# A decoder layer with a routed feed-forward on one core: the drain of the attention pipeline is put in a new order on all engines

## The chip, the cores and the metric

One core of a Trainium2 chip runs the whole kernel. Its engines are TensorE (PE, with PEld for its weight loads), VectorE (DVE), ScalarE (ACT), GpSimd (POOL) and SyncE (SP, here only a queue that issues DMAs). The metric is the device time of one execution in microseconds (us), as the median of several runs.

## The reference, cut to what matters

The layer has three parts, each followed by a residual sum and a layer norm over 32 sequences of 128 tokens with 128 channels:

```
x = layernorm(x + state_space_block(x))          # here z-gate times a precomputed factor, then W_out
q, k, v = x@WQ.T, ctx@WK.T, ctx@WV.T             # 8 heads of 16
scores  = q @ k.T / sqrt(16)
attn    = softmax(scores, axis=heads)            # over the 8 heads, not over the keys
x = layernorm(x + (attn @ v) @ WO.T)
logits  = (x @ w_red) @ normalized(wg).T         # 8 experts
idx, score = argmax(softmax(logits)), its value
x = layernorm(x + score * (gelu(x @ w1[idx] + b1[idx]) @ w2[idx] + b2[idx]))
```

Each token goes to one expert only, so the kernel sorts tokens by expert and runs the feed-forward on tiles of 128 tokens of one expert.

## The kernel before, in words

The 4096 tokens are worked on as 8 units of 4 sequences (512 tokens). `unit(a)` on each engine is one turn of a software pipeline that holds several units at once: it mixes unit a+2, scores unit a+1, finishes the attention of unit a, and routes units a-1 and a-2. Each engine has its own program, written out by hand, and waits on semaphores for the others. The order in each program is fixed; an engine that waits holds up everything behind it.

For one unit, the attention runs in 4 blocks j. DVE takes the maximum over heads (`maximum`, L926), and subtracts it (`shift`, L932). ACT takes the exponential (`exps`, L651). PE sums over heads (`head_sum`, L434). DVE takes the reciprocal (`inverse`, L942). POOL multiplies (`normalize`, L1247; the very last block is multiplied by DVE in `last_weights`, L948). PE makes the context (`context`, L447). A head sum may start only when the reciprocal before it is done, since both use one PSUM buffer. After four blocks ACT copies the context (`copy_context`, L715), PE projects it (`project`, L459), and DVE adds the residual and makes statistics (`ln2`, L981 to L917). POOL raises the variance to the power -0.5 (`ln2_power`, L1277 to L1281). ACT normalizes (`normed_x2`, L727), PE turns it (`turn_x2`, L470), ACT copies (`copy_x2T`, L736), PE makes the logits (`route_logits`, L479).

Routing then goes: DVE `best_logit` (L990 to L993), POOL `ranks` (L1287), DVE `best_rank` (L999), POOL `onehots` (L1296, L1300), PE `positions` (L494 to L499), DVE `count` and `own_positions` (L1005 to L1013), ACT `route_exp` (L743, or a tanh for the last unit, L745), DVE `gate_score` (L1020 to L1026), POOL `places` and `scatter` (L1317: four indirect DMAs that write the unit's rows into `expert_lists` in DRAM).

The expert part has 39 tiles. A tile table says at which row of the lists a tile begins and which expert it has. The table is made in three pieces by DVE: tiles 0 to 12 after units 0 to 4 (`first_table`, L1071 to L1053), tiles 13 to 24 and tiles 25 to 38 after all units (`middle_counts`, `middle_table`, `last_counts`, `last_table`). `middle_counts` also says where the lists end (`pads_at`, L1088). SP reads the table (`place`, L266), fetches the tile's rows (`rows`, L272) and its first weights and biases, 322 KB (`weights`, L278), into 6 slots. Ahead of tile 12's weights SP waits for `pads_at` and writes three pads of 65 KB (`pads`, L282 and L283). Ahead of tile 13's rows it waits until every scatter has landed.

For a tile t, PE turns the rows (`turn_rows`, L517), ACT copies them (`copy_rows`, L782), PE makes the hidden layer (`hidden`, L528), ACT applies gelu (L790), DVE adds the second bias (`with_bias`, L1151), PE makes the second product (`second`, L543) and DVE the residual (`residual`, L1160 to L1164). After tile 5 and each later group DVE works out the inverse root (`inverse_root`, L1173 to L1184, 12 operations in a chain). ACT normalizes (L800) and POOL stores with an indirect DMA (L1347). `second(t)` waits until `residual(t-2)` is done.

The "drain" is what stands in each program after the last `unit(6)`: the end of unit 7's attention, the routing of units 5, 6 and 7, and the tile loop `for t in range(2, NT + 2)` with the routing of the last unit written in at given t. The names in the diff use z = UN - 1 = 7.

## Time and profile before

| | |
|---|---|
| median of 3 runs | 310.88 us (310.78 to 311.73) |
| the profiled execution | 311.95 us, of which the span of its instructions is 310.1 us |
| busy in the span | PE 86%, DVE 76%, POOL 62%, ACT 58% |
| loads of weights for the expert tiles | 39 of 322 KB, 3.7 us from issue to landing |
| loads of rows for the expert tiles | 39 of 65 KB, 2.7 us from issue to landing |
| TensorE's clock over the span | 0.958 of full speed on average |

Times in the profile count from the start of the span. A row of a timeline gives the start, the duration from the first start to the last end, engine, line, operation, the tiles written and read with their shapes, the number of instructions, and in brackets how long the engine had idled before, and for whom.

### The profile page before, as it was taken

To read this page: it belongs to the slowest core of one execution; us is meant where nothing else is said; L and a number is where in the kernel's file an instruction comes from. 1 tells how busy PE (TensorE), PEld (TensorE's weight loads), DVE (VectorE), ACT (ScalarE), POOL (GpSimd) and SP (SyncE) were. 2 spreads that over 40 slices of the span, in tenths; PEclk is the share of its full clock that TensorE was granted. 3 is DMA by queue.
4 is the path that set the end of the run, shared out by engine and by line. 5 is a ranking of instruction groups with operands and counts; after the bars stand their busy time and mean duration, and the time that the engine had idled before them with its cause. 6 is when DMAs were issued, how large, how long until landed. Compare 5 with 4: busy or idle time off the path is not lost.

```text
span 310.1 us, 7671 instructions
## 1 busy us (share of the span) xinstructions
PE 265.6 (86%) x2452; PEld 221.8 (72%) x2452; DVE 236.6 (76%) x693; ACT 180.5 (58%) x448; POOL 192.7 (62%) x198
## 2 busy tenths in 40 slices
PE   4998859999999999999999968769877998999700
PEld 3453546878888788887888858669776888998700
DVE  4995088899899999999999895465876864768840
ACT  4654745284566746666465624447547757798810
POOL 4306953765848798997989877554416433364671
PEclk9999998999999999999999996979999999999975
DMA  5970020020201802010000011847437778887110
GB/s 166 353 300 34 2 68 0 3 70 0 70 2 38 320 21 78 26 36 25 13 11 28 2 34 47 223 121 192 136 106 206 206 199 228 269 245 217 39 32 1
DMA packets 20791, 32.31 MB, mean 104 GB/s; under 512 B 3758, under 2 KB 10242, under 8 KB 20624
## 3 DMA queue, kind: packets, MB, share of 16 engines
q1 hardware_dynamic: 17984, 27.40, 29.5%
q0 software_dynamic: 2400, 4.30, 4.0%
q8 instruction: 21, 0.34, 0.5%
q14 instruction: 18, 0.15, 0.2%
q10 hardware_dynamic: 368, 0.11, 0.2%
HBM read 26.97 MB, written 5.28 MB: 104 GB/s over the span
## 4 chain that ended last, share of the span: by engine, by line
PE 53%; DVE 19%; issue 7%; POOL 6%; ACT 5%; SPq 4%; DMA 3%; POOLq 1%; ACTq 0%
PE ps L434 17%; PE ps L543 6%; PE ps L528 5%; PE ps L423 5%; PE ps L376 4%; PE ps L447 4%; PE ps L398 3%; DMA late<-in_w1b 3%; POOL E L1247 2%; DVE E L932 2%; PE ps L479 2%; POOL expert_lists L1317 2%; DVE rsd L1160 2%; DVE late L878 2%; DVE mx L926 1%
## 5 line engine op out<-in xcount | busy, mean ns | idle before, releaser
L1247 POOL TENSOR_TENSOR E<-E,re 128x1024 f32<-128x1024 f32 x31 | 73.4, 2367 | 24.2 <-DVE re L942 23.7
L434 PE MATMUL ps<-E,cst 128*128 128x128 f32 x512 | 67.9, 287 | 7.5 <-DVE re L942 3.9
L434 PEld LDWEIGHTS ps<-E,cst 128*128 128x128 f32 x512 | 61.8, 198 | 15.8 <-ACT E L651 9.5
L1347 POOL DMA_INDIRECT out<-ot,xr x39 | 38.6, 990 | 39.3 <-ACT ot L800 32.5
L543 PE MATMUL ps<-sz,late 128*128 x312 | 43.6, 284 | 7.0 <-DVE rsd L1160 5.9
L528 PE MATMUL ps<-xrT,late 128*128 128x128 f32 x312 | 43.2, 282 | 4.0 <-DMA late<-in_w1b 2.6
L543 PEld LDWEIGHTS ps<-sz,late 128*128 128x128 f32 x312 | 38.7, 195 | 9.6 <-issue 9.6
L790 ACT ACTIVATE late<-ps,late 128x128 f32<-128x128 f32 x156 | 44.4, 380 | 0.0
L528 PEld LDWEIGHTS ps<-xrT,late 128*128 128x128 f32 x312 | 38.6, 195 | 6.1 <-DMA late<-in_w1b 5.9
L1317 POOL DMA_INDIRECT expert_lists<-x,idx x32 | 32.1, 1003 | 16.5 <-issue 8.7
L926 DVE TENSOR_REDUCE mx<-ps 128x128 f32<-128x1024 f32 x32 | 38.6, 1206 | 4.9 <-PE ps L423 3.9
L651 ACT ACTIVATE E<-E 128x1024 f32<-128x1024 f32 x32 | 33.7, 1053 | 14.0 <-DVE E L932 13.8
L932 DVE TENSOR_TENSOR E<-ps,mx 128x1024 f32<-128x1024 f32 x32 | 38.4, 1220 | 0.7
L942 DVE RECIPROCAL re<-ps 128x128 f32<-128x128 f32 x32 | 30.5, 952 | 5.9 <-PE ps L434 5.7
L782 ACT ACTIVATE xrT<-ps 128x128 f32<-128x128 f32 x39 | 10.9, 279 | 29.0 <-PE ps L517 28.5
L1151 DVE SCALAR_TENSOR_TENSOR xb<-late,xr 128x128 f32<-128x128 f32 x39 | 13.7, 350 | 17.8 <-PE ps L528 17.7
L1257 POOL TENSOR_TENSOR sz<-sz,yd 128x512 f32<-128x512 f32 x12 | 14.9, 1275 | 11.9 <-DVE sz L958 11.9
L447 PE MATMUL ps<-E,vbd 128*32 128x128 f32 x512 | 21.1, 283 | 0.5 <-POOL E L1247 0.4
L800 ACT ACTIVATE ot<-rsd,nb,rs 128x128 f32<-128x128 f32 x39 | 17.9, 514 | 3.9 <-DVE nb L1184 3.9
L423 PE MATMUL ps<-qbd,kt 32*128 32x256 f32 x256 | 19.3, 417 | 0.0
L344 PE MATMUL ps<-E,wz 128*128 128x512 f32 x32 | 17.2, 662 | 0.3 <-DMA E<-in_x_t 0.3
L447 PEld LDWEIGHTS ps<-E,vbd 128*32 128x32 f32 x512 | 12.2, 110 | 6.3 <-issue 3.2
(188 smaller groups left out, 425.2 us busy)
## 6 DMA issues: line engine op xcount, KB each, us to landing
late<-in_w1b SPq DMA_DIRECT2D x39, 322.0 KB, 3.7
xr<-expert_lists SPq DMA_DIRECT2D x39, 65.0 KB, 2.7
E<-in_x_t SPq DMA_DIRECT2D x8, 256.0 KB, 6.6
qbd<-in_ctx_t SPq DMA_DIRECT2D x8, 256.0 KB, 6.7
xk<-in_x_tok SPq DMA_DIRECT2D x8, 256.0 KB, 3.2
ct_in<-in_ctx_t SPq DMA_DIRECT2D x8, 256.0 KB, 3.1
sz<-in_w SPq DMA_DIRECT2D x1, 2048.0 KB, 9.7
out<-ot,xr POOLq DMA_INDIRECT x39, 3.1
```

The lines of the kernel that those rows point to most:

```text
L423: last = mm(pair[:, g * HV:(g + 1) * HV, j % 2, :], kt[rows, u, j * P:(j + 1) * P], qbd[rows, u % NB, :, j, :], start=True, stop=True, til ...
L434: last = mm(SM, ident, E[:, j, h, :], start=(h == 0), stop=(h == H - 1))
L447: last = mm(CT[pair * 2 * DH:(pair + 1) * 2 * DH, j * P:(j + 1) * P], vbd[:, u % 2, j, at:at + 2 * DH], E[:, j, 2 * pair + odd, :], start= ...
L528: last = mm(ps[:, t % 2, c * P:(c + 1) * P], w1t[:, t % NX, c * P:(c + 1) * P], xrT[:, t % NQ, :], start=True, stop=True)
L543: last = mm(ps[:, 3 + t % 2, 0:P], hT[:, t % GT, c * P:(c + 1) * P], w2s[:, bass.ds(e * FF + c * P, P)], start=(c == 0), stop=(c == FC - 1))
L651: A(E[:, j, :, :], E[:, j, :, :], ACT.Exp).then_inc(S["exp_ready"], 1)
L790: last = A(hT[:, t % GT, c * P:(c + 1) * P], ps[:, t % 2, c * P:(c + 1) * P], ACT.Gelu, bias=w1t[:, t % NX, FF + c:FF + c + 1])
L926: link(V.tensor_reduce(mx[:, j % 2, :], pair[:, :, j % 2, :].rearrange("p h q -> p q h"), AX.X, ALU.max))
L932: V.tensor_tensor(E[:, j, :, :], pair[:, :, j % 2, :], mx[:, j % 2, :].unsqueeze(1).to_broadcast([P, H, P]), ALU.subtract).then_inc(S["shi ...
L1247: G.tensor_tensor(E[:, j, :, :], E[:, j, :, :], re[:, j % 2, :].unsqueeze(1).to_broadcast([P, H, P]), ALU.mult).then_inc(S["attn_ready"], 1)
L1317: G.indirect_dma_start(out=lists, out_offset=bass.IndirectOffsetOnAxis(ap=idx[:, u % 2, t:t + 1], axis=0), in_=x2[:, u % 2, t, :], in_offs ...
L1347: G.indirect_dma_start(out=out, out_offset=bass.IndirectOffsetOnAxis(ap=xr[:, t % NR, P + 1:ROW].bitcast(U32), axis=0), in_=ot[:, t % NO, ...
```

## The change: what it does

No operation is changed in what it computes, and the number of tiles is the same. The order in the drain is changed, and one function form: the score of unit 6 is now made with the tanh form too, which before only unit 7 had: the gelu table is now loaded ahead of it.

- DVE: `shift(7,3)` leaves the end of `unit(6)` and comes after `inverse(7,1)`, which now stands ahead of `first_table` with it. `ln2(6)` comes after `inverse(7,2)`, `best_rank(5)` ahead of it. The routing of unit 6 moves into the tile loop (t = 2 to 4), and that of unit 7 moves from t = 5, 6 to t = 6, 7, 8. `middle_counts` moves from t = 7 to t = 9, the other table pieces by one to three turns.
- ACT: `variance_x2(6)` and `exps(7,3)` leave `unit(6)`. The gelu table is loaded right after `exps(7,3)`. `copy_rows(1)` and `gelu(0)` stand ahead of `copy_context(7)`. `normed_x2(7)`, `copy_x2T(7)`, `route_exp(7)` each move one turn later.
- POOL: `ln2_power(6)` moves behind `normalize(7,2)`, `ln2_power(7)` ahead of `onehots(6)`.
- PE: `turn_rows(0)` ahead of `positions(5)`. `turn_x2(6)` behind `project(7)`. `route_logits(6)` and `positions(6)` into the tile loop. `turn_x2(7)`, `route_logits(7)`, `positions(7)` and `counts` move to t = 5, 6, 8, 9 from 4, 5, 6, 7.
- SP: the table entry, rows and weights of a tile are issued together, tile by tile, for tiles 0 to 12; before, 5 entries and 5 loads of rows ran ahead.

```diff
 @block.sync
-            sp.wait_ge(S["table_ready"], 1)
-            for t in range(AHEAD):
-                place(t)
             for n, q in enumerate(rows_out):
                 sp.wait_ge(q, 16 * ((SOON + 1) // 2))
-            for t in range(AHEAD):
+            sp.wait_ge(S["table_ready"], 1)
+            for t in range(FULL1):
+                place(t)
                 rows(t)
-            sp.wait_ge(S["pad_ready"], 1)
-            for t in range(FULL1):
                 if t == FULL1 - 1:
+                    sp.wait_ge(S["pad_ready"], 1)
                     sp.wait_ge(S["pads_at"], 1)
                     for e in range(3):
                         pads(e)
                 weights(t)
-                if t + AHEAD < FULL1:
-                    place(t + AHEAD)
-                    rows(t + AHEAD)
 @block.tensor
-            positions(z - 2)
             head_sum(z, 3)
             turn_rows(0)
+            positions(z - 2)
             context(z, 2)
-            turn_x2(z - 1)
             hidden(0)
             turn_rows(1)
-            route_logits(z - 1)
             context(z, 3)
             hidden(1)
             turn_rows(2)
             project(z)
-            positions(z - 1)
+            turn_x2(z - 1)
             for t in range(2, NT + 2):
                 second(t - 2)
                 hidden(t)
                 turn_rows(t + 1)
+                if t == 2:
+                    route_logits(z - 1)
                 if t == 4:
+                    positions(z - 1)
+                if t == 5:
                     turn_x2(z)
-                if t == 5:
+                if t == 6:
                     route_logits(z)
-                if t == 6:
+                if t == 8:
                     positions(z)
-                if t == 7:
+                if t == 9:
                     counts(1, UN)
 @block.scalar
             z = UN - 1
             route_exp(z - 2)
-            normed_x2(z - 1)
-            copy_x2T(z - 1)
+            exps(z, 3)
+            nc.scalar.preload_act_table_set("gelu_and_others")
+            variance_x2(z - 1)
             copy_rows(0)
             copy_rows(1)
-            route_exp(z - 1)
+            normed_x2(z - 1)
+            gelu(0)
             copy_context(z)
-            nc.scalar.preload_act_table_set("gelu_and_others")
             copy_rows(2)
-            gelu(0)
             gelu(1)
+            copy_x2T(z - 1)
             for t in range(2, max(OUT_STEP) + 1):
                 copy_rows(t + 1)
                 gelu(t)
                 if t == 2:
+                    route_exp(z - 1)
+                if t == 3:
                     normed_x2(z)
-                if t == 4:
+                if t == 5:
                     copy_x2T(z)
-                if t == 6:
+                if t == 7:
                     route_exp(z)
 @block.vector
             z = UN - 1
+            inverse(z, 1)
+            shift(z, 3)
             first_table()
-            inverse(z, 1)
-            ln2(z - 1)
             best_rank(z - 2)
             inverse(z, 2)
-            own_positions(z - 2)
-            count(z - 2)
+            ln2(z - 1)
             inverse(z, 3)
             last_weights()
+            count(z - 2)
+            own_positions(z - 2)
             gate_score(z - 2)
-            best_logit(z - 1)
             with_bias(0)
-            best_rank(z - 1)
-            gate_score(z - 1)
             with_bias(1)
-            count(z - 1)
             ln2(z)
-            own_positions(z - 1)
             for t in range(2, NT + 2):
                 with_bias(t)
                 residual(t - 2)
...
-                if t == 5:
+                if t == 6:
                     best_logit(z)
+                if t == 7:
                     best_rank(z)
-                if t == 6:
+                if t == 8:
                     count(z)
                     own_positions(z)
                     gate_score(z)
-                if t == 7:
+                if t == 9:
                     middle_counts()
-                if t == 8:
+                if t == 10:
                     middle_table()
...
 @block.gpsimd
             z = UN - 1
             normalize(z, 2)
+            ln2_power(z - 1)
             places(z - 2)
             scatter(z - 2, 0)
             scatter(z - 2, 1)
             ranks(z - 1)
+            ln2_power(z)
             onehots(z - 1)
-            ln2_power(z)
```

## Rows read from the trace of the kernel before

**Rows 1.** Timeline of the queue of SP around tiles 12 to 14.
```profile
225.37 2.57 SPq L283 DMA_DIRECT2D expert_lists<-pad  x3
...
228.19 0.35 SPq L278 DMA_DIRECT2D late<-in_w1b  x1
...
230.79 0.35 SPq L272 DMA_DIRECT2D xr<-expert_lists  x1
```

**Rows 2.** Timeline of PE: hidden layers of tile 14 and of two tiles without waits.
```profile
237.85 1.16 PE L528 MATMUL ps<-xrT,late 128*128 128x128 f32 x8 [0.77 <-DMA late<-in_w1b]
...
270.08 1.06 PE L528 MATMUL ps<-xrT,late 128*128 128x128 f32 x8
...
271.97 1.06 PE L528 MATMUL ps<-xrT,late 128*128 128x128 f32 x8
```

**Rows 3.** Timeline of DVE: end of unit(6), table, reciprocals.
```profile
181.08 2.35 DVE L932 TENSOR_TENSOR E<-ps,mx 128x1024 f32<-128x1024 f32 x2
...
183.91 0.16 DVE L1073 TENSOR_TENSOR_SCAN cn<-cn 1x8 f32<-1x8 f32 x1
...
185.78 0.14 DVE L1053 COPY tb<-tb 1x1 f32<-1x1 f32 x1
...
185.85 0.96 DVE L942 RECIPROCAL re<-ps 128x128 f32<-128x128 f32 x1
```

**Rows 4.** Timeline of PE: head sums 2 and 3 of unit 7, first second product.
```profile
186.96 3.75 PE L434 MATMUL ps<-E,cst 128*128 128x128 f32 x16 [3.85 <-DVE re L942]
...
191.86 2.12 PE L434 MATMUL ps<-E,cst 128*128 128x128 f32 x16
...
204.62 1.15 PE L543 MATMUL ps<-sz,late 128*128 x8 [0.76 <-issue]
```

**Rows 5.** Timelines of POOL and SP: block 1's product, first five loads of rows.
```profile
186.89 2.35 POOL L1247 TENSOR_TENSOR E<-E,re 128x1024 f32<-128x1024 f32 x1 [2.20 <-DVE re L942]
...
189.39 3.09 SPq L272 DMA_DIRECT2D xr<-expert_lists  x5
```

**Rows 6.** Timelines of POOL and DVE early in the kernel, side by side.
```profile
22.64 2.51 POOL L1257 TENSOR_TENSOR sz<-sz,yd 128x512 f32<-128x512 f32 x2 [11.94 <-DVE sz L958]
...
22.83 1.10 DVE L895 TENSOR_SCALAR g<-wgs,g 8x16 f32<-8x16 f32 x1
...
24.05 1.18 DVE L898 CAST before<-cst 128x128 bf16<-128x128 f32 x1
```

**Rows 7.** Busy time by stretches: start:end, length, PE busy, granted clock, DMA.
```profile
185.30:192.15 6.85, 5.19 (x40) 0.51 0.14 32
...
205.80:209.20 3.40, 3.40 (x18) 0.51 0.00 0
...
224.30:226.50 2.20, 0.02 (x2) 1.00 0.19 61
...
226.30:229.70 3.40, 2.99 (x24) 1.00 0.39 87
```

**Rows 8.** Timeline of ACT: x2's normalization, context copy, gelu of two tiles.
```profile
191.39 1.63 ACT L727 ACTIVATE x<-xs,nb,rs 128x128 f32<-128x128 f32 x4
...
199.13 0.58 ACT L715 ACTIVATE ctT<-ps 128x512 f32<-128x512 f32 x1
...
201.20 2.17 ACT L790 ACTIVATE late<-ps,late 128x128 f32<-128x128 f32 x8
```

**Rows 9.** Timeline of DVE: residual 5, inverse root of tiles 0 to 5, lists' ends.
```profile
220.61 0.34 DVE L1160 SCALAR_TENSOR_TENSOR rsd<-ps,xr,xb 128x128 f32<-128x128 f32 x1
...
224.20 0.17 DVE L1184 SCALAR_TENSOR_TENSOR nb<-mv,rs 128x6 f32<-128x6 f32 x1
...
224.47 0.15 DVE L1088 TENSOR_TENSOR pad_at<-eoff,cn 1x8 int32<-1x8 f32 x1
```

**Rows 10.** Timelines of PE and POOL: positions and scatters of unit 7.
```profile
217.38 0.19 PE L494 MATMUL ps<-base_b,ones_b 128*128 128x32 bf16 x1
...
224.76 0.96 POOL L1317 DMA_INDIRECT expert_lists<-x,idx  x1 [0.30 <-issue]
```

More of the change, by code:

```diff
@@ L455, in project @@
                     pe.wait_ge(S["ctx_copied"], u + 1)
-                    at_least(pe, S["diff_ready"], u)
+                    at_least(pe, S["diff_ready"], min(u, UN - 2))
+                    at_least(pe, S["ln2_sum"], u)
                     pe.wait_ge(S["qbd_ready"], min(u + 3, UN))
@@ L476, in route_logits @@
                     pe.wait_ge(S["x2T_copied"], u + 1)
-                    pe.wait_ge(S["ln2_sum"], u + 1)
+                    pe.wait_ge(S["ln2_sum"], u + 1 if u < UN - 2 else UN)
+                    at_least(pe, S["diff_ready"], u)
                     for t in range(UB):
@@ L741, in route_exp @@
                     act.wait_ge(S["diff_ready"], u + 1)
-                    if u < UN - 1:
+                    if u < UN - 2:
                         A(er[:, :, :], df[:, :, :], ACT.Exp).then_inc(S["gate_exp"], 1)
@@ L767, in unit @@
                 exps(a + 1, 2)
-                variance_x2(a)
-                exps(a + 1, 3)
+                if a < UN - 2:
+                    variance_x2(a)
+                    exps(a + 1, 3)
             for u in range(UN - 2):
@@ L1018, in gate_score @@
                     dve.wait_ge(S["gate_exp"], u + 1)
-                    if u < UN - 1:
+                    if u < UN - 2:
                         link(V.tensor_reduce(r4[:, 4, :], er[:, :, :], AX.X, ALU.add))
@@ L1140, in unit @@
                 shift(a + 1, 2)
-                shift(a + 1, 3)
+                if a < UN - 2:
+                    shift(a + 1, 3)
             for a in range(-2, UN - 1):
@@ L1209, in _ @@
                 if t == 2:
+                    best_logit(z - 1)
+                    best_rank(z - 1)
+                if t == 3:
+                    count(z - 1)
+                    gate_score(z - 1)
+                if t == 4:
+                    own_positions(z - 1)
+                if t == 5:
                     first_taken()
-                if t == 5:
+                if t == 6:
                     best_logit(z)
+                if t == 7:
                     best_rank(z)
-                if t == 6:
+                if t == 8:
                     count(z)
@@ L1217, in _ @@
                     gate_score(z)
-                if t == 7:
+                if t == 9:
                     middle_counts()
-                if t == 8:
+                if t == 10:
                     middle_table()
-                if t == 13:
+                if t == 15:
                     middle_taken()
-                if t == 14:
+                if t == 16:
                     last_counts()
-                if t == 15:
+                if t == 17:
                     last_table()
@@ L1338, in unit @@
                 onehots(a - 1)
-                ln2_power(a)
+                if a < UN - 2:
+                    ln2_power(a)
             for a in range(-2, UN - 1):
```

## The prediction

> **What bounds the kernel now.** I read the page first: PE is busy 86% of the span, all others less. A sum of busy time says little here, as the change touches only the stretch from 181 us to about 235 us. So I read the chain of waits from its end. From the end back to tile 15 it runs through PE, the loads of weights and DVE's inverse roots, none of which the change touches. The reader is to see in the queue of SP that around tiles 12 to 14 it has no gap: three pads, the weights of tile 12, a fourth pad, the rows of tile 13, each 1.1 us or so behind the other, its own issue time [rows 1]. PE waits for its weights behind it [rows 2]. So the end follows the issue of tile 13's rows, 230.79 us, and what sets it: the lists' ends, which DVE gives at 224.47 + 0.15 = 224.62 us [rows 9]. From there SP needs 6.17 us to tile 13's rows. The last scatter of unit 7 must also have landed. It is issued at 224.76 us [rows 10]; a scatter lands some 2.5 us later, so it has 2 us to spare today. After tile 14 I take the remaining time as fixed. The question is what the change does to 224.62.
>
> **The change, part by part.** I walk both sides in two stretches, up to PE's first second product, `second(0)`, and from there to the lists' ends. Before they are 204.62 us [rows 4] and 224.62 - 204.62 = 20.0 us.
>
> *Stretch 1, the reciprocal ahead of the table.* DVE ends the two last `shift` of `unit(6)` at 181.08 + 2.35 = 183.43 us [rows 3]. One of them moves away (2.35 / 2 = 1.17), so `inverse(7,1)` runs from 182.25 to 183.2 us instead of 185.85 to 186.81 [rows 3]. `head_sum(7,2)` on PE, which idled 3.85 us for it and then ran 3.75 us at half clock [rows 4, 7], starts at 183.5 and takes 2.05 us (its neighbour took 2.12 [rows 4]). It is done at 185.6 instead of 190.7 us: 5.1 us gained at this point. `shift(7,3)` then ends at 184.35 us.
>
> *What the table now meets.* POOL is free at 186.89 - 2.20 = 184.69 us [rows 5] and has its reciprocal. So `normalize(7,1)` runs from 184.75 to 187.1 us, beside the table, which starts at 184.3. Before, the product came after the table. This matters: early in the kernel a TENSOR_SCALAR on 8x16 elements took 1.10 us and a CAST 1.18 us when POOL ran the two products of 1.25 us each (22.64 to 25.15), and both DVE operations ended just when one of them did [rows 6]. The table is a chain of such small operations, of 0.14 to 0.35 us each when nothing holds them (0.16 and 0.14 in [rows 3]). I take it that DVE stops at its fourth operation until 187.1 us. From that operation, L1073 at 183.91, to the table's last at 185.92 it is 2.0 us [rows 3]. Table ready at 187.1 + 2.0 = 189.1 us, against 186.9 with no hold (185.92 + 0.95). Bounds of this term: 0 and 2.3 us. I take 2.2, the rows being so plain.
> The Trainium skill, page "SBUF — State Buffer", section "Who interferes with whom", says that the two engines share one pair of ports by a lock held for a whole instruction, and that DVE operations with two SBUF inputs need it too. The trace agrees for two forms, 1.10 and 1.18 us [rows 6]; by the page the hold begins at L1073, the scan, and by rows alone at the next TENSOR_SCALAR, 0.2 us later, so 2.2 or 2.0.
>
> *Head sum 3.* It needs `inverse(7,2)`, which now stands behind the table: 189.2 to 190.15 us. PE is idle from 185.6 to 190.3 but for `context(7,1)`, 0.65 us. An idle of 3.85 us was followed by 6.85 us at a granted 0.51 [rows 7]. An idle of 2.20 us between busy stretches was not followed by a fall: 1.00 before and after [rows 7]. Here are 1.6 and 2.4 us with 0.65 between, nearer to the first. I take the low clock: 3.75 us, `head_sum(7,3)` ends at 194.05 us; at full clock it would be 192.35. Before it ended at 191.86 + 2.12 = 193.98 [rows 4]. All of the 5.1 us is gone at this point.
> The Trainium skill, page "TensorE: Matmul & The Clock Gate", section "HAM oscillation — how this bites in real kernels", says that a kernel whose bursts of matmuls are shorter than its waits runs each burst at the low clock. The first idle row agrees, the second doesn't; by the page the sum is the one I take, by the second row it is 1.7 us less.
>
> *To second(0).* SP: table at 189.1, one entry of the table instead of five ahead of the first rows (five took from 185.9 to 189.39 [rows 5], 0.7 each), rows(0) at 189.9, weights(0) at 190.5 us, landed at 194.2. They are no bound. From `head_sum(7,3)` on the chain is: `turn_rows(0)`, `positions(5)`, `context(7,2)` 1.05 us (0.5 more at low clock); `hidden(0)` 0.95; turn and copy of tile 1's rows 0.45; `normed_x2(6)` 1.65; `gelu(0)` 1.05 (half of 2.17); context copy 0.6 [rows 8]; hand-over 0.15. Sum 5.9 + 0.5, so `project(7)` starts at 200.45 us. Then `project(7)` 0.9 and `turn_x2(6)` 0.45 us, and nothing to wait for: `second(0)` at 201.8 us or, if the clock comes back earlier, 200.0. Before, `positions(6)` stood here, which waited for `onehots(6)` and left 0.76 us of idle behind it [rows 4]; now it comes later. I take 201.4 us: 3.2 us earlier than 204.62. The bounds are 198.2 (no hold, full clock) and 202.5.
>
> *Stretch 2, from second(0) to the lists' ends.* Before: residual 5 at 220.61, that is 16.0 us after `second(0)` [rows 4, 9]; its statistics and the inverse root to 224.37, count and ends to 224.62. After: the routing pieces lie in other turns, but their PE work is the same. A free turn of the tile loop is 271.97 - 270.08 = 1.9 us [rows 2]. Turns to residual 5: 2.85 (with the logits of unit 6), 2.0, 2.35 (`positions(6)`), 2.8 (`hidden(5)` waits for its rows' copy behind `normed_x2(7)`), 2.8 (logits of unit 7), 2.0, and 0.15 to the residual: 14.95 us. That is 1.05 less than before, where 1.6 us of low clock lay in it (205.80 to 209.20 [rows 7]). Then residual, statistics and inverse root, 220.61 to 224.37 = 3.75 us [rows 9]: 18.7. Now `best_rank(7)` stands behind this, which before was done ahead of it; 0.2, `onehots(7)` 0.6 on POOL: `positions(7)` on PE at 19.5, for which PE has waited since 16.8. Before, they ran at 217.38 without such a wait [rows 10]. Then the first `second` behind it (7) at 20.4, `hidden(9)` to 22.35, residual 7 to 23.2, statistics and two small operations 0.75: the lists' ends at 23.95, if the clock stays. PE's 2.7 us idle with positions and 0.6 behind it looks like the one before 205.8 us, so I add half of the 0.9 us that a slow `hidden(9)` costs: 24.4. Bounds 23.95 to 24.85. So this stretch grows by 4.4 us, 3.8 of it the two turns by which `middle_counts` moves.
>
> *Sum.* 201.4 + 24.4 = 225.8, against 224.62: +1.2. SP's 6.17 us and all behind it go with it. The last scatter is issued some 26.4 us after `second(0)`, 227.8, lands at 230.3 us, and tile 13's rows wait at least until 231.0; the other path gives 232.0, so it doesn't bind. Later pieces of the table (two turns later) come long before tile 25's rows are fetched. What the extra idle ahead of tile 12 does to the clock is hidden: `hidden(14)` waits for weights anyway [rows 2]. I round to +1.1 us. The profiled execution took 311.95 us, 1.07 above the median, so it would become 313.05; on the median's footing 310.88 + 1.1 = 312.0 us.
>
> **The rivals.**
> 1. *No hold of the table by POOL.* For it: in the attention loop DVE and POOL work side by side, and a product takes the same 2.35 us [rows 5]. Against: those DVE operations read PSUM, and the two early ones were held [rows 6]. `head_sum(7,3)` then ends at 190.0 us at full clock, `second(0)` at 198.2, the ends at 222.2 to 223.0. The scatter would bind at 228.3 to 229.2: -2.1 us, 308.8. This is the case on the other side. It decides where `second(0)` comes before 200.0 us, as 200.2 + 24.4 = 224.6.
> 2. *Hold, but the clock is back early.* `second(0)` at 200.0, ends at 224.3: -0.3 (-0.9 to +0.6), 310.6 us. For it: the 2.20 us row. Against: the 3.85 us row.
> 3. *The end hangs on the tile stream, not on SP.* If PE made up the later issue, 3.2 us of earlier `second(0)` would stay: 307.7. Against: SP's gapless queue [rows 1].
> 4. *More is lost between tiles 8 and 14.* PE waits 2.7 us for positions and some 3 us for tile 12's weights; if both bring the low clock and DVE's residuals come so late that the weights of tiles 14 and on wait for them, it is +3, 313.9. For it: PE has little slack in these turns.
> 5. *The tanh form or the early gelu table costs by itself.* Unit 6's score then takes five operations on DVE, 1.2 instead of 0.4 us, in a turn where DVE has slack; counted above as nothing. If it delays its turn: +0.8, inside the forecast's range.
>
> **How the numbers follow.** Forecast (hold, low clock; +0.4 to +2.2): 0.42. Rival 1: 0.15. Rival 2: 0.25. Rival 3: 0.08. Rival 4: 0.10. A 0.3% change, 0.93 us, is about what a measurement can tell from none. Faster by more: 0.02 + 0.13 + 0.04 + 0.08 = 0.27. Slower by more: 0.32 + 0.10 = 0.42. Within: 0.08 + 0.02 + 0.21 = 0.31. The range reaches from just below rival 1 to rival 4: 308.3 to 314.0. The forecast's own range is 311.3 to 313.1.
>
> **What would show it.** In the profile after: the table's chain of small operations has a hole of 2.2 us that ends with POOL's product at about 187.1; if it is gapless, rival 1 holds. `head_sum(7,3)` takes 3.7 us and not 2.1. `second(0)` starts at 201.4. PE idles 2.7 us ahead of `positions(7)`, right behind an inverse root on DVE. The ends come 24.4 us after `second(0)`, tile 13's rows at 231.9 us, and from there all is as before, shifted. It is wrong if the shift at tile 13 and at the end differ by over 1 us.

## The result, and the profile after

Timed in turns on the same chip, the changed kernel took 313.98 us (median of 13 runs, 311.97 to 315.83) and the kernel before 311.73 us (13 runs, 309.43 to 313.91). The ratio is 1.0078, with a 95% interval of 1.0048 to 1.0109: it is slower by 0.78%, about 2.3 us. The prediction said slower by 1.1 us (312.0 us). The sign was right; the size is over twice what was predicted, and that is the miss that this section and the experiments have to explain. The 312.0 us stood on a median of 310.88 us for the kernel before, from three runs; with 13 runs that median is 311.73, so 0.85 of the 2.0 us between 312.0 and 313.98 belong to the kernel before and not to the change. The ratios and their intervals leave out executions over 1.5% above the fastest of the same kernel, and the one execution that was profiled in experiment 2 (312.81 us) is one of these.

The profiled execution took 313.98 us, of which the span is 312.2 us. The first lines of the page of the kernel after:

```profile
span 312.2 us, 7681 instructions
PE 265.8 (85%) x2452; PEld 223.7 (72%) x2452; DVE 238.8 (77%) x696; ACT 180.3 (58%) x448; POOL 192.5 (62%) x198
```

The sums of busy time say nothing new. The places to read are those that the prediction walked. First the stretch from the last `shift` of unit 6 to `second(0)`, in the timeline of the kernel after, PE, DVE and POOL in order of time (start, duration, engine, line, operation, tiles, count, in brackets the idle time before it and whom it waited for):

```profile
183.47 2.05 PE L429 MATMUL ps<-E,cst 128*128 128x128 f32 x16 [0.34 <-ACT E L650]
184.36 2.69 DVE L1036 TENSOR_SCALAR cni<-cn 1x8 int32<-1x8 f32 x1
184.66 2.36 POOL L1256 TENSOR_TENSOR E<-E,re 128x1024 f32<-128x1024 f32 x1
187.09 0.16 DVE L1037 CAST cn<-cni 1x8 f32<-1x8 int32 x1
187.07 0.64 PE L442 MATMUL ps<-E,vbd 128*32 128x128 f32 x16 [1.55 <-POOL E L1256]
189.04 0.14 DVE L1056 COPY tb<-tb 1x1 f32<-1x1 f32 x1
189.21 0.94 DVE L945 RECIPROCAL re<-ps 128x128 f32<-128x128 f32 x1
190.29 3.38 PE L429 MATMUL ps<-E,cst 128*128 128x128 f32 x16 [2.57 <-DVE re L945]
193.96 0.69 PE L442 MATMUL ps<-E,vbd 128*32 128x128 f32 x16
196.37 0.33 PE L514 MATMUL ps<-cst,xr 128*128 128x128 f32 x1 [0.64 <-DMA xr<-expert_lists]
200.29 1.16 PE L455 MATMUL ps<-wqkvo,ctT 128*128 128x128 f32 x8 [1.74 <-ACT ctT L714]
201.72 1.06 PE L540 MATMUL ps<-sz,late 128*128 x8
```

The reader is to see one small row with a large number. The table's second operation, a TENSOR_SCALAR on 1x8 elements, takes 2.69 us; the row of the same engine behind it, a CAST of the same size, takes 0.16. It ends at 187.05, when POOL's product ends (187.02). The whole table takes 5.0 us by it (184.18 to 189.18), where it took 2.57 in the kernel before (183.35 to 185.92). It is ready at 189.18 us, where the prediction had 189.1. The reciprocal for `head_sum(7,3)` stands behind the table, so this head sum starts at 190.29 (predicted 190.3), at the low clock. It took 3.38 us, where the two head sums of [rows 4] took 3.75 and 2.12. `second(0)`, the last row, comes at 201.72 us (predicted 201.4).

Then the stretch from `positions(7)` to the rows of tile 13, in the same view of the same kernel:

```profile
219.83 0.17 DVE L1188 SCALAR_TENSOR_TENSOR nb<-mv,rs 128x6 f32<-128x6 f32 x1
219.91 0.18 DVE L1002 TENSOR_REDUCE r<-rk 128x4 f32<-128x32 f32 x1
220.90 0.19 PE L491 MATMUL ps<-base_b,ones_b 128*128 128x32 bf16 x1 [2.52 <-POOL oh L1309]
221.91 2.07 PE L540 MATMUL ps<-sz,late 128*128 x8 [0.71 <-issue]
223.77 1.56 PE L525 MATMUL ps<-xrT,late 128*128 128x128 f32 x8
226.61 0.15 DVE L1091 TENSOR_TENSOR pad_at<-eoff,cn 1x8 int32<-1x8 f32 x1
227.48 0.96 POOL L1326 DMA_INDIRECT expert_lists<-x,idx  x1 [0.30 <-issue]
227.59 2.56 SPq L283 DMA_DIRECT2D expert_lists<-pad  x3
230.39 0.35 SPq L278 DMA_DIRECT2D late<-in_w1b  x1
231.51 0.33 SPq L283 DMA_DIRECT2D expert_lists<-pad  x1
233.03 0.35 SPq L272 DMA_DIRECT2D xr<-expert_lists  x1
```

`best_rank(7)` (L1002, 219.91) stands right behind the last operation of the inverse root (219.83), and PE idles 2.52 us for what follows from it, as predicted. What was not predicted in its size is in the next two rows. `second(7)` takes 2.07 and `hidden(9)` 1.56 us, where they take 1.14 and 1.06 at full clock (experiment 7). The ends (226.61 + 0.15 = 226.76) come 25.04 us after `second(0)`, not 24.4. SP then needs 6.27 us to the rows of tile 13, gapless as in [rows 1]. They are issued at 233.03 instead of 230.79 us (+2.24), and the span ends 2.1 us later (312.2 against 310.1). The granted clock of three stretches of the kernel after (window, its length, busy time and count of PE, PEld, DVE, ACT, POOL, then PE's clock, DMA share and GB/s):

```profile
190.20:193.70 3.50, 3.41 (x18) 3.38 (x19) 1.90 (x10) 0.30 (x1) 3.38 (x2) 0.57 0.44 117
221.40:224.80 3.40, 2.89 (x13) 2.90 (x14) 1.21 (x7) 0.00 (x0) 1.39 (x3) 0.50 0.02 5
235.10:241.90 6.80, 6.02 (x27) 5.73 (x28) 2.52 (x11) 3.39 (x12) 3.31 (x4) 0.50 0.79 224
```

The second is the one that the prediction had charged at half. Of the two levels (1.2 and 2.4 GHz) PE had the lower for 3.4 us there, right behind an idle of 2.52 us, a few products, and an idle of 0.71 us. The last stretch, 6.8 us long, follows the wait of 3.54 us for tile 12's weights.

### The profile page after: what moved, and what is told of

Its sections match the earlier page's. It is cut to its first block, busy times and chain, and to the rows that moved or that the text cites. A ratio compares the mean times of both kernels' runs of the same rounds, so it can differ in the third digit from the quotient of the medians.

```text
span 312.2 us, 7681 instructions
## 1 busy us (share of the span) xinstructions
PE 265.8 (85%) x2452; PEld 223.7 (72%) x2452; DVE 238.8 (77%) x696; ACT 180.3 (58%) x448; POOL 192.5 (62%) x198
## 4 chain that ended last, share of the span: by engine, by line
PE 56%; DVE 17%; issue 6%; ACT 6%; POOL 5%; DMA 4%; SPq 3%; POOLq 1%; ACTq 0%
PE ps L429 15%; PE ps L540 8%; PE ps L525 7%; PE ps L418 4%; PE ps L371 4%; PE ps L442 3%; PE ps L393 3%; POOL E L1256 2%; DMA xr<-expert_lists 2%; PE ps L476 2%; PE ps L455 2%; DVE late L881 2%; DVE E L935 2%; DVE mx L929 1%; PE ps L402 1%
## 5 line engine op out<-in xcount | busy, mean ns | idle before, releaser
L540 PE MATMUL ps<-sz,late 128*128 x312 | 45.5, 292 | 4.1 <-DVE rsd L1164 2.9
L540 PEld LDWEIGHTS ps<-sz,late 128*128 128x128 f32 x312 | 40.3, 202 | 6.1 <-issue 5.6
L525 PEld LDWEIGHTS ps<-xrT,late 128*128 128x128 f32 x312 | 39.5, 198 | 6.3 <-DMA late<-in_w1b 5.8
L418 PE MATMUL ps<-qbd,kt 32*128 32x256 f32 x256 | 18.3, 400 | 0.0
```

Source lines behind the costliest of these rows:

```text
L418: last = mm(pair[:, g * HV:(g + 1) * HV, j % 2, :], kt[rows, u, j * P:(j + 1) * P], qbd[rows, u % NB, :, j, :], start=True, stop=True, til ...
L525: last = mm(ps[:, t % 2, c * P:(c + 1) * P], w1t[:, t % NX, c * P:(c + 1) * P], xrT[:, t % NQ, :], start=True, stop=True)
L540: last = mm(ps[:, 3 + t % 2, 0:P], hT[:, t % GT, c * P:(c + 1) * P], w2s[:, bass.ds(e * FF + c * P, P)], start=(c == 0), stop=(c == FC - 1))
```

## The experiments

The start of the drain differs by up to 1 us from run to run, by work long before the change. So places are compared within a run, or after taking off the offset of one row that no edit touches (`df` of unit 5 on DVE, at 179.75 us in the kernel after). Where a place is given "in the frame of after", this is done. One execution of each kernel is profiled, and places differ between executions even so: the kernels of experiments 3 and 7 have the same order as the kernel after up to `second(0)`, and have it at 201.0 and 200.9 us in the frame of after, not at 201.72.

**1. POOL's product held back until the table is done.** This asks whether POOL is what stretches the table's operation.

```
                 if real(u) and (u, j) != (UN - 1, UB - 1):
+                    if (u, j) == (UN - 1, 1):
+                        pool.wait_ge(S["table_ready"], 1)
                     pool.wait_ge(S["recip_ready"], UB * u + j + 1)
```

> Edit on the kernel after: POOL's product of unit 7's block 1 waits for the first tile table, so that it no longer runs beside it; nothing else. Theory A (POOL's product holds DVE's small table operations, as in the kernel after, where the table's first TENSOR_SCALAR took 2.69 us and the table was ready at 189.2 us): that operation falls to 0.16 us or so (up to some 0.5 beside a scatter's issue), the table is ready at 186.7 to 187.0 us, the product then runs 187.0 to 189.3. Rival B (the hold comes from something else in DVE, such as the reciprocal or shift ahead of it): the operation still takes over 2 us and the table is ready at 189.2. On the total: context 1 comes 2.2 us later but head sum 3 can start at 189.4 instead of 190.3, so -0.9 to +0.5 us against the kernel after.

Measured: 313.39 us (one execution). The timeline of DVE in this kernel, the same two operations as above:

```profile
185.22 0.16 DVE L1036 TENSOR_SCALAR cni<-cn 1x8 int32<-1x8 f32 x1
187.42 0.14 DVE L1056 COPY tb<-tb 1x1 f32<-1x1 f32 x1
```

The operation that took 2.69 us beside POOL takes 0.16 without it. The table is ready at 186.7 us in the frame of after, 2.5 us sooner. That POOL's product holds it is shown, not only argued; in the kernels of experiments 3, 7 and 8, which keep the order of the kernel after here, the operation takes 2.68 to 2.70 us again. Nothing is won by it in this kernel: the product now runs after the table, `context(7,1)` stands ahead of `head_sum(7,3)` on PE and waited 3.66 us for it, and `second(0)` comes at 201.6 in the same frame (201.7 in after).

**2. The table ahead of the reciprocal again.**

```
+            first_table()
             inverse(z, 1)
             shift(z, 3)
-            first_table()
             best_rank(z - 2)
```

> Edit on the kernel after: the tile table stands ahead of inverse(7,1) and shift(7,3) instead of behind them; the rest of the new order stays. Theory A (the collision with POOL's product and the low clock that follows it make stretch 1 late): table ready at 184.9 to 185.2 us, no operation of it over 0.5 us; inverse(7,1) ends at 185.8; head sum 3 starts near 189.1 and ends at 191.2 at full clock or 192.8 at the low one; second(0) at 199.3 to 200.8 (201.7 in the kernel after), and the lists' ends, tile 13's rows and the end of the span each 1 to 2.4 us earlier than in the kernel after: 311.6 to 313.0 us, about the kernel before. Rival B (stretch 1 is bound by something else, such as the rows' landing): second(0) stays within 0.5 us of 201.7 and the time within 0.5 us of the kernel after.

Measured: 310.91 us (10 runs, 308.02 to 313.41), ratio to the kernel before 0.9946 (0.9912 to 0.9981). Two rows of PE and one of SP's queue in this kernel's timeline:

```profile
191.23 2.02 PE L429 MATMUL ps<-E,cst 128*128 128x128 f32 x16 [0.57 <-DVE re L945]
200.44 1.06 PE L540 MATMUL ps<-sz,late 128*128 x8
231.65 0.35 SPq L272 DMA_DIRECT2D xr<-expert_lists  x1
```

The table (ready at 185.69) is now made before POOL has its reciprocal. `head_sum(7,2)` waits for it and pays (3.35 us after 2.63 us of idle), but `head_sum(7,3)` is at full clock again, and `second(0)` comes at 199.5 us in the frame of after: 2.3 us sooner than there, 1.4 to 1.6 us sooner than in experiments 3 and 7. Head sum 3 ends 1.4 us sooner (192.3 against 193.7 us); most of the rest is the 0.64 us for which PE waited for tile 1's rows in the kernel after and does not wait here. Tile 13's rows follow (230.7 in that frame, 2.4 sooner). So the reciprocal in front of the table, which looked like 5.1 us of gain at its own place, cost the kernel 1.4 to 2.4 us at these places. By the ratios (0.9946 against 1.0078) it cost 1.3%, some 4 us, but their intervals leave anything from 2 to 6 us. With this one edit taken back, what is left of the change is a small gain over the kernel before, 0.2 to 0.9%. Where this gain arises is not shown: in the execution that was profiled tile 13's rows come at 230.7 us, as in the kernel before (230.8).

**3. The last unit's routing one turn sooner**, ahead of the inverse root of tiles 0 to 5.

```
-                if t == 8:
+                if t == 7:
                     positions(z)
-                if t == 9:
+                if t == 8:
                     counts(1, UN)
...
                 if t == 6:
                     best_logit(z)
-                if t == 7:
                     best_rank(z)
-                if t == 8:
+                if t == 7:
                     count(z)
...
-                if t == 9:
+                if t == 8:
                     middle_counts()
```

> Edit on the kernel after: best_rank(7) stands directly behind best_logit(7) at t = 6, ahead of the inverse root; count, own_positions and gate_score of unit 7 at t = 7, positions(7) on PE at t = 7, counts and middle_counts at t = 8, middle_table at t = 9, each one turn earlier. Stretch 1 is the same. Theory A (in stretch 2 best_rank(7) waits behind the inverse root, PE waits for it with the tile stream and then runs at the low clock, and SP's queue then sets the end): PE's idle ahead of positions(7), 2.5 us, falls under 0.3; the lists' ends come 21 to 21.8 us behind second(0) instead of 25.0, tile 13's rows at 229.2 to 230.5 instead of 233.0, and the time is 2.4 to 3.6 us less than the kernel after, 310.4 to 311.6, the same as the kernel before or up to 1 us less. Rival B (the end follows the tile stream's PE work, not tile 13's rows): the rows come 3 us earlier but the end moves by under 1 us. Rival C (the lists' ends are bound by the scatters or by positions at the new place): the rows move by under 1.5 us.

Measured: 312.34 us (10 runs, 311.81 to 316.46), ratio 1.0012 (0.9977 to 1.0046). In the frame of after the ends came 4.1 us sooner (`pad_at` at 222.40 us in its own trace), yet tile 13's rows only 1.3 us sooner (231.59). What SP waited for there (us in total, times, longest):

```profile
SPq L300 <- DMA expert_lists<-x,idx: 2.9, 1, 2.9
```

The gain was lost on SP's queue, in this wait for the last scatter, which landed 5.0 us after its issue; the last scatter landed after 2.5 us in the kernel before and 3.3 in the kernel after. The prediction had called the scatter "2 us to spare"; with the ends earlier it becomes the bound.

**4. Both edits.**

> Both edits of the two runs before: table ahead of inverse(7,1), unit 7's routing one turn sooner with best_rank(7) ahead of the inverse root. Theory A (two separate losses on one chain): the gains add, second(0) at 199.3 to 200.8, tile 13's rows at 227.5 to 229, time 4 to 5.5 us under the kernel after: 308.5 to 310 us, 0.5 to 1% faster than the kernel before. Rival B (beyond some point the tile stream, at 1.9 us a turn, or the loads take over as the bound): under 1 us better than the better one of the two edits alone.

Measured: 310.72 us (9 runs, 308.55 to 312.57), ratio 0.9953 (0.9913 to 0.9993): no more than edit 2 alone. The timeline of this kernel from the last scatter on:

```profile
224.78 0.96 POOL L1325 DMA_INDIRECT expert_lists<-x,idx  x1 [0.30 <-issue]
225.04 0.35 SPq L278 DMA_DIRECT2D late<-in_w1b  x1
226.16 0.33 SPq L283 DMA_DIRECT2D expert_lists<-pad  x1
230.75 0.35 SPq L272 DMA_DIRECT2D xr<-expert_lists  x1
```

and what SP waited for from 218 to 232 us in the same kernel (us in total, times, longest):

```profile
SPq L293 <- DVE pad_at L1091: 4.2, 1, 4.2
SPq L300 <- DMA expert_lists<-x,idx: 3.2, 1, 3.2
```

The last of the four scatters, with its time to landing:

```profile
expert_lists<-x,idx POOLq DMA_INDIRECT x1, 5.1
```

Between the fourth pad and the rows there are now 4.6 us instead of 1.5. SP waits 3.2 us for a scatter, and the trace gives 5.1 us from issue to landing for the last of the four, 2.5 for their median. In this kernel the weights of tile 12 are issued 0.26 us behind the last scatter; in the kernel after it was 2.9 us behind.

**5 and 6. The inverse root behind the routing, or behind the counts.** The root of tiles 0 to 5 is a chain of 12 operations, 2.4 us, in front of `count(7)` on DVE. It is taken out of `residual(5)` and put behind `gate_score(7)` in turn 7 (run 5), or behind `middle_counts` in turn 8 (run 6). Both start from run 4.

```
                     if t == tiles[-1]:
                         link(last)
-                        inverse_root(tiles[0] % NO, q + 1)
+                        if tiles[0] > 0:
+                            inverse_root(tiles[0] % NO, q + 1)
...
                     gate_score(z)
+                    inverse_root(0, 2 * GT)
```

> Edit on the kernel with both earlier edits: the inverse root of tiles 0 to 5 moves from inside residual(5) to behind gate_score(7), in the same turn t = 7. In that kernel the last scatter of unit 7 took 5.1 us to land instead of 2.5, issued at 224.78, just ahead of tile 12's weights at 225.04, and SP waited 3.2 us for it ahead of tile 13's rows (230.75 us). Theory A (the scatter is the bound there, and its late landing comes from the weights' packets in front of its own): the scatters are issued some 2.7 us sooner, the last at 222.1, land within 2.3 to 2.8 us, SP's wait is gone, tile 13's rows are issued 1.5 us behind the last pad, at 227.5 to 228, and the time falls by 2.5 to 3.2 us against the kernel with both edits, to 307.5 to 308.2 on its footing. Rival B (a later part of the drain takes over as the bound, for instance the loads of weights or the stream at 1.9 us a turn): rows of tile 13 come at 227.7 but the end moves by less than 1.5 us. Rival C (the landing takes 5 us for another reason): the last scatter takes 5 us again and the rows come at 228.0 or later, behind a wait.

> Edit on the kernel with both earlier edits: the inverse root of tiles 0 to 5 moves behind middle_counts, turn t = 8. Theory A: besides the sooner scatters the lists' ends come 1 to 1.5 us sooner than in the kernel with both edits, 219.8 to 220.3 us instead of 221.4, so tile 13's rows at 226.3 to 227.2 and the time 3.3 to 4.2 us under the kernel with both edits. Rival B (the loads or the tile stream are the bound by now): the same time as with the root in turn 7.

Measured: 308.81 us (6 runs, 307.58 to 309.17) for run 5, ratio 0.9906 (0.9878 to 0.9935); 308.95 us (6 runs, 307.48 to 309.73) for run 6, ratio 0.9906 (0.987 to 0.9941). Both beat the kernel before by 0.9%. The timeline of run 5, the same four rows as in run 4:

```profile
221.88 0.96 POOL L1327 DMA_INDIRECT expert_lists<-x,idx  x1 [0.30 <-issue]
224.62 0.35 SPq L278 DMA_DIRECT2D late<-in_w1b  x1
225.74 0.33 SPq L283 DMA_DIRECT2D expert_lists<-pad  x1
227.24 0.35 SPq L272 DMA_DIRECT2D xr<-expert_lists  x1
```

In the frame of after the last scatter is issued 1.9 us sooner and the weights 0.6 us later than in run 4, so that the scatter is now 2.7 us ahead of them. It lands in 3.4 us, SP does not wait for it, and the rows follow the last pad by 1.5 us: they come 2.5 us sooner than in run 4, as theory A said. The time came down by less than its 2.5 to 3.2 us: the ratios, 0.9953 and 0.9906, lie 0.5% or 1.5 us apart, and their intervals overlap. Run 5's span, 305.8 us, is that of the fastest of its six runs. In run 6 the ends came 1.1 us sooner still in the frame of after (219.9 against 221.1) and the rows 0.9 us sooner (226.6 against 227.5), and PE waited 1.6 us for a residual that stood behind the late root. The medians, 308.81 and 308.95, show no gain of the one over the other; with six runs each and a spread of 2 us, a few tenths would not be seen.

**7. A fill on PE ahead of `positions(7)`**, 20 products that nobody reads, to keep the clock up.

```
                 if t == 8:
+                    for _ in range(20):
+                        mm(W0[:, 2 * P:3 * P], ident, ident, start=True, stop=True)
                     positions(z)
```

> Edit on the kernel after: 20 products of 128 columns, whose results nobody reads, stand on PE ahead of positions(7), where PE idles 2.5 us. They add to the computation and change none of its results. Theory A (the low clock behind that idle lengthens second(7) and hidden(9) and so the lists' ends): PE is busy through the stretch, the granted clock stays at full, second(7) and hidden(9) take 1.15 and 1.06 us instead of 2.07 and 1.56, and the lists' ends come 1.0 to 1.6 us sooner behind second(0) (23.5 to 24.0 instead of 25.0 us), the time 1.0 to 1.6 us less than the kernel after. Rival B (the clock falls anyway, or the fill itself delays positions): the ends stay at 24.7 or more behind second(0).

Measured: 314.11 us (8 runs, 312.46 to 316.19), ratio 1.0078 (1.0043 to 1.0113), the same as the kernel after. The rows of PE in this kernel that answer to the slow ones above, and the first one behind the wait for weights:

```profile
221.85 1.14 PE L540 MATMUL ps<-sz,late 128*128 x8
222.83 1.06 PE L525 MATMUL ps<-xrT,late 128*128 128x128 f32 x8
233.11 2.08 PE L525 MATMUL ps<-xrT,late 128*128 128x128 f32 x8 [4.32 <-DMA late<-in_w1b]
```

The clock stayed up: 1.14 and 1.06 us for 2.07 and 1.56. From the start of `positions(7)` to the ends it took 225.30 - 221.70 = 3.6 us, against 226.76 - 220.90 = 5.86. So the low clock and the 0.71 us of issue are worth 2.26 us in this stretch. But the fill ran on too long: counted from `second(0)` (200.67 us here), the positions started at 21.0 us and not at 19.18, which takes 1.85 of the 2.26 away, and the ends came 24.6 us after `second(0)`, not 25.04: later than theory A's 23.5 to 24.0. On SP the weights of tile 12 took 1.01 us to issue and the rows of tile 13 waited 0.4 us for a scatter, so that even the 0.4 us was gone there. The price of the low clock and the issue behind it was measured, and this fill doesn't buy it back.

**8. SP's old order**: five tiles' rows ahead of the first weights.

```
-            for t in range(FULL1):
+            for t in range(AHEAD):
                 place(t)
                 rows(t)
+            for t in range(FULL1):
...
                 weights(t)
+                if t + AHEAD < FULL1:
+                    place(t + AHEAD)
+                    rows(t + AHEAD)
```

> Edit on the kernel after: SP reads five entries and issues five loads of rows ahead of the first weights, as in the kernel before; the waits for scatters stay ahead of the table. Theory A (SP's tile-by-tile order is not what costs): table ready at 189.2, rows(0) at 190.3 and the next four spaced by 1 us, so PE's wait of 0.64 us for tile 1's rows goes, but weights(0) come at 195.0 us and hidden(0) waits until 198.7 instead of 194.6: head for second(0) 3 to 4 us later, at 205 to 206, and the time 3 to 4 us more than the kernel after. So the new order of SP is worth that much in the kernel after. Rival B (weights are not waited for): second(0) within 1 us of 201.7.

Measured: 317.90 us (one execution; the slowest of the 13 of the kernel after took 315.83). SP and PE in this kernel's timeline:

```profile
189.94 5.22 SPq L272 DMA_DIRECT2D xr<-expert_lists  x5
195.43 0.33 SPq L278 DMA_DIRECT2D late<-in_w1b  x1
198.54 2.08 PE L529 MATMUL ps<-xrT,late 128*128 128x128 f32 x8 [4.21 <-DMA late<-in_w1b]
```

The first weights go out at 195.43, and `hidden(0)` waits 4.21 us for them. `second(0)` comes at 205.85 us, 4.4 later in the frame of after, and tile 13's rows at 237.44, 4.7 later. With a table that is late, the new order on SP is worth some 4 us. In the kernel after, this part of the change is good.

**9. Tile 12's weights behind the scatters' landing**, from run 4. It asks whether the weights are what made the last scatter late.

```
                     for e in range(3):
                         pads(e)
-                weights(t)
-            pads(3)
-
-            for n, q in enumerate(rows_out):
-                sp.wait_ge(q, 16 * (UN // 2 + n // UB))
+                    pads(3)
+                    for n, q in enumerate(rows_out):
+                        sp.wait_ge(q, 16 * (UN // 2 + n // UB))
+                weights(t)
```

> The kernel with both edits (table ahead of the reciprocal, routing one turn sooner), and SP issues tile 12's 322 KB of weights behind the fourth pad and behind its wait for unit 7's scatters, instead of ahead of both. Theory A: the weights, issued 0.26 us behind the last scatter, are what made it land 5.1 us after its issue. Then it lands some 2.5 us after issue, SP's wait for it is under 2 us, and tile 13's rows are issued some 4 us behind the last scatter instead of 5.97, whatever the weights' lateness costs PE. Rival B: the late landing comes from the scatters themselves or from the pads that run beside them; then it still lands about 5 us after its issue, and tile 13's rows come 6.5 us or more behind the last scatter.

Measured: 310.40 us (one execution). The last scatter with its time to landing, then the weights of tile 12 and the rows of tile 13 in this kernel:

```profile
expert_lists<-x,idx POOLq DMA_INDIRECT x1, 3.2
228.68 0.35 SPq L278 DMA_DIRECT2D late<-in_w1b  x1
229.80 0.35 SPq L272 DMA_DIRECT2D xr<-expert_lists  x1
```

The last of the four scatters now lands 3.2 us after its issue, not 5.1; SP waits 1.9 us for scatters instead of 3.2; tile 13's rows (229.80 us) come 4.7 us behind the last scatter (225.12) instead of 6.0. So in this comparison, of one execution each, the weights' transfer issued right behind the scatter made it 1.9 us late. The other kernels fit. The last scatter took 5.1 and 5.0 us where the weights were issued 0.26 and 0.42 us behind it (runs 4 and 3), and 2.3 to 3.5 us where they came 0.65 us or more behind it, in the other ten. Why it is 2.3 us in some of those ten and 3.5 in others was not traced further; theory A had the cause right and its floor (2.5) was too low.

**10. The inverse root behind the counts in the kernel before**, and nothing else.

```
                 if t == 7:
                     middle_counts()
+                    inverse_root(0, 2 * GT)
```

> The kernel before, with the inverse root of tiles 0 to 5 moved behind the middle counts in the same turn and nothing else. Theory A: there too the root stands 2.4 us deep in front of the lists' ends, and everything behind follows SP: the ends come at about 222.2 us instead of 224.62, tile 13's rows at 228.6 instead of 230.79, the time 2.2 us less (ratio 0.993). Rival B: the last scatter, issued at 224.8, meets tile 12's weights, which SP now issues at 225.8 instead of 228.2, lands late, and the rows are issued at 230 or later: at most 0.8 us less (ratio 0.997 or more). Rival C: the scatters, which need PE's and DVE's routing of unit 7 ahead of the root, are unmoved, but the delayed inverse root holds ScalarE's output and PE by its ring of slots, and the time is the same or more.

Measured: 310.72 us (12 runs, 308.67 to 311.73) beside 311.64 for the kernel before (17 runs), ratio 0.9984 (0.9957 to 1.0011). In the profiled execution the ends came at 221.25 us, 3.4 sooner, and tile 13's rows at 228.48, 2.3 sooner; but this was the fastest of its 12 runs, and the interval shuts out a ratio of 0.993. SP, DVE and PE in this kernel's timeline:

```profile
222.01 2.60 SPq L283 DMA_DIRECT2D expert_lists<-pad  x3
225.18 0.35 DVE L1160 SCALAR_TENSOR_TENSOR rsd<-ps,xr,xb 128x128 f32<-128x128 f32 x1
225.67 1.15 PE L543 MATMUL ps<-sz,late 128*128 x8 [1.98 <-DVE rsd L1160]
225.75 0.35 SPq L278 DMA_DIRECT2D late<-in_w1b  x1
228.48 0.35 SPq L272 DMA_DIRECT2D xr<-expert_lists  x1
```

and the PE row that answers to it in the kernel before:

```profile
226.49 1.15 PE L543 MATMUL ps<-sz,late 128*128 x8 [2.18 <-DVE rsd L1160]
```

The 1.1 us that are lost between the ends and the rows lie on SP's queue. Tile 12's weights (225.75) follow the three pads (done at 224.61) by 1.1 us instead of 0.25 in [rows 1]: they wait 0.9 us for a free slot, that is for a residual on DVE (225.18) that now stands behind the moved root. This is half of rival C, on the weights and not on PE, whose wait of 1.98 us was 2.18 us in the kernel before. Rival B's late scatter is there only in part: it landed 3.5 us after its issue and SP waited 0.3 us for it, so the rows were not held to 230 us, though the time is what B forecast. What held back the other runs is open. The edit alone is at best a small gain; the 0.9% of runs 5 and 6 need the rest of the new drain as well.

## Why the prediction came out as it did, point by point

- **The hold of the table by POOL** (predicted 2.2 us, ready at 189.1): it is there, and shown by run 1. The table was ready at 189.18 us, because the product ended when the sum said (187.02, predicted 187.1); the hold itself cost 2.5 us, not 2.2, and the table began 0.17 us before the sum had it (184.18, predicted 184.35). Its form was another: I wrote that the chain would have a hole and stop at the scan or at the TENSOR_SCALAR behind it. It has none; the very first TENSOR_SCALAR (L1036), ahead of the scan, is itself 2.69 us long. The Trainium skill, page "SBUF — State Buffer", section "Who interferes with whom", says that such an operation may take the shared pair of ports and that whichever of the two engines comes second is blocked outright for the other's whole instruction. The trace agrees that DVE was blocked until the product's end: 2.69 us, against 0.16 us in run 1. On who came second it does not agree: by the starts as drawn DVE came first (184.36 us, the product 184.66), and it was held all the same.
- **Head sum 3 at low clock**: right in kind, 190.29 us and 3.38 instead of 3.75 us. Experiment 2 took both the hold and this low clock away and put a low clock on head sum 2; `second(0)` came at 199.5 us in the frame of after, between the 198.2 of rival 1 (no hold) and the 200.0 of rival 2 (full clock). These two figures are not what the chain of the prediction gives: 190.0 and 192.35 with its 5.9 and 1.35 us behind them are 197.25 and 199.6, and no term is named for the rest.
- **`second(0)` at 201.4**: 201.72, so +0.3, and this is partly luck. The context copy held `project(7)` as said (200.29 against 200.45), and the two steps behind it came to 1.43 us, 1.35 in my sum. But the clock did come back earlier than in the sum: head sum 3 ended at 193.67 and not 194.05, and `context(7,2)` behind it took 0.69 us, near the 0.65 of full clock. What took this back was PE's wait of 0.64 us for tile 1's rows (196.37), where I had written that the rows and weights "are no bound". In experiments 3 and 7 that wait is missing and `second(0)` comes at 201.0 and 200.9 us, so the 0.3 us is within what executions differ by.
- **From `second(0)` to residual 5, 14.95 us**: 14.96. To `positions(7)`, 19.5 us: 19.18, with PE idle ahead of it for 2.5 us.
- **The mis-sized term**: "PE's 2.7 us idle with positions and 0.6 behind it looks like the one before 205.8 us, so I add half of the 0.9 us that a slow `hidden(9)` costs: 24.4". The low clock did come, and it took `second(7)` (0.9 us more) as well as `hidden(9)` (0.5 more): from the start of the one to the end of the other it is 3.42 us, where my sum has 1.95, so 1.5 us against the 0.45 charged. The like row was even named, [rows 7], with a stretch of 1.6 us of loss. Then I took half of one matmul group, as if a chance of one half were a cost of one half, and as if the slow stretch began one group later than the idle. The term was 1.0 us short. The ends came only 0.64 us late against the sum (25.04 and not 24.4 us after `second(0)`), because `positions(7)` came 0.32 us before its place in the sum and the hand-over to residual 7 was shorter too. Run 7 puts the low clock and the issue gap of 0.71 us together at 2.26 us there.
- **The rest of the miss**: predicted +1.1, measured +2.24 at tile 13's rows. This stretch is 0.64 of the difference, `second(0)` 0.32, SP's queue 0.10, and my rounding of 1.18 to 1.1 the last 0.08. Together 1.14.
- **The end follows tile 13's rows**: from their issue to the end of the span it is 79.3 us before and 79.2 after, and 78.0 to 79.4 in the ten runs, while the issue itself moved over 10 us. From `second(0)` to the end it is 105.5 to 110.6 us in the kernels that start from the kernel after. This part of the argument, which carried the whole sum, holds to within 1.3 us, and rival 3 (the end hangs on the tile stream) falls for these kernels.
- **The rivals**: rival 1 (no hold) fell by run 1, rival 2 (hold, full clock) by the row of 3.38 us. Rival 4 said that more would be lost between tiles 8 and 14, 313.9 us, and gave two reasons. The first, a low clock behind the positions, is what happened (and behind the wait for tile 12's weights); the second, DVE's residuals late enough to hold the weights of tiles 14 and on, did not, as the distance of 79.2 us shows. The stretch of 6.8 us at low clock behind tile 12's weights cost nothing that can be seen at the end. I had kept rival 4's first half inside my forecast, at a half of its price, and so gave it 1 chance in 10 as a rival. That its 313.9 us is near the 313.98 measured is luck: 0.85 us of it is the footing of 310.88, and its +3 was +2.25.

## What to carry to other kernels

Before a chain of tiny DVE operations is moved beside a long POOL product, ask what each of them may be held by: a 0.16 us operation became 2.69 us long, and the reciprocal put in front of the chain was what released that product. When something late is made earlier, read next which transfers will now be issued side by side: here a scatter that had 2 us to spare landed up to 2.6 us later and took back two thirds of a gain of 4.1 us. If a low clock is likely at a place, charge it in full for every matmul group of that stretch and put the doubt into the chances, not into the price.

## What the runs showed of the hardware that was not expected

- The operation that is held is drawn as a long operation, not as a gap: its row starts at 184.36 us, ahead of the product's own at 184.66, and no wait is shown for it.
- The last of four equal scatters landed in 5.1 us when 322 KB of weights were issued 0.26 us behind it (run 4), in 3.2 us when they were held back (run 9), and in 3.4 and 3.3 us when they came 2.7 us later (run 5) and 2.9 us later (the kernel after). The first of the four in run 10, with the weights of tile 11 issued 0.3 us behind it, landed in 4.7 us. In these kernels the median of the four is 2.4 to 2.6 us, in run 10 it is 3.8. Other scatters were late for reasons that were not traced: in run 7 the second and third took 3.8 and 4.1 us.
- In the kernel after, a low clock of 3.4 or 6.8 us followed three idles on PE that were broken by short work only: 2.57 us ahead of `head_sum(7,3)`, 2.52 + 0.71 us at `positions(7)`, 3.54 us at tile 12. But in run 4 an idle of 2.63 us ahead of `head_sum(7,2)` was followed by 2.02 us at full clock, and in run 2, with the same idle, by 3.35 us at the low one. From these rows an idle of this length can't be told to cost its clock or not.
